# Feed-forward slabs in sequence instead of interleaved, and the transposed layer norm copied out by VectorE

## What was changed

It has two parts. In the feed-forward stages the down projection of a slab is no longer held back and interleaved with the next slab's first gates: it is issued whole, behind the slab's own ups, and the next slab's gates follow it. Gate and up loads are both put in the queue at the top of a slab. Gates and ups share the four PSUM banks 0 to 3 in turn, where gates had two and ups the other two. In the layer norm, the copy of a transposed chunk out of PSUM moves from ScalarE (`activation`, Copy) to VectorE (`tensor_copy`). Lines for debugging that are off here are left out.

```diff
@@ layer_norm_to_xn
-            em.op("scalar", lambda s, xnv=xnv, bv=bv: s.activation(xnv, bv, AF.Copy),
+            em.op("vector", lambda v, xnv=xnv, bv=bv: v.tensor_copy(xnv, bv),
                   reads=[bkey], writes=[kXN[f][c] for f in range(KC)])
@@ ffn_phase
-                    bank = (g * 4 + m4) % 2           # gates
...
-                    bank = 2 + (g * 4 + m4) % 2       # ups
...
-        pending = None
         for j in range(nsl):
...
-            gates0 = gate_emitters(j, 0, wg_sl, wg_k)
-            if pending is not None:
-                gi, di = 0, 0
-                while gi < len(gates0) or di < len(pending):
-                    if di < len(pending):
-                        pending[di]()
-                        di += 1
-                    if di < len(pending):
-                        pending[di]()
-                        di += 1
-                    if gi < len(gates0):
-                        gates0[gi]()
-                        gi += 1
-                pending = None
-            else:
-                for e in gates0:
-                    e()
-            if not (skip_gw0 and j == 0):
-                em.dma("wl", lambda sy, a=wu_sl, j=j: sy.dma_start(
-                    out=a[:].rearrange("p (k h) -> p k h", h=SLAB), in_=scr_u[:, j]),
-                    reads=[f"scrT_wup_r{r}" for r in range(HID // 128)], writes=[wu_k])
-            up_block(j, 0, wu_sl, wu_k)
-            for e in gate_emitters(j, 1, wg_sl, wg_k):
-                e()
-            up_block(j, 1, wu_sl, wu_k)
...
-            pending = down_emitters(j, wd_sl, wd_k, last=(j == nsl - 1))
-        for e in pending:
-            e()
+            if not (skip_gw0 and j == 0):
+                em.dma("wl", lambda s, a=wg_sl, j=j: s.dma_start(
+                    out=a[:].rearrange("p (k h) -> p k h", h=SLAB), in_=scr_g[:, j]),
+                    reads=[f"scrT_wgate_r{r}" for r in range(HID // 128)], writes=[wg_k])
+                em.dma("wl", lambda s, a=wu_sl, j=j: s.dma_start(
+                    out=a[:].rearrange("p (k h) -> p k h", h=SLAB), in_=scr_u[:, j]),
+                    reads=[f"scrT_wup_r{r}" for r in range(HID // 128)], writes=[wu_k])
+            for hs in range(2):
+                for g in range(4):
+                    for m4 in range(4):
+                        m = 4 * hs + m4
+                        bank = (g * 4 + m4) % 4
...
+                for g in range(4):
+                    for m4 in range(4):
+                        m = 4 * hs + m4
+                        hc = m
+                        bank = (g * 4 + m4) % 4
...
+            em.dma("wl", lambda s, a=wd_sl, j=j: s.dma_start(
+                out=a[:].rearrange("p (k h) -> p k h", h=D), in_=scr_d[:, j]),
+                reads=[f"scrT_wdown_s{j}r{r}" for r in range(D // 128)], writes=[wd_k])
             for c in range(NCH):
                 for n in range(2):
                     bank = 4 + (c * 2 + n) % 3
...
```

More of the change, by code:

```diff
@@ L581, in ffn_phase @@
         layer_norm_to_xn(prestats=prestats)
+        if tap:
+            em.dma("st", lambda g: g.dma_start(out=dbg_xn, in_=XN[:]),
+                   reads=[k for row in kXN for k in row], writes=["DBGXN"])
         nsl = NSLAB if DBG_SLABS is None else DBG_SLABS
[L583 to L589, removed]
-                    bank = (g * 4 + m4) % 2
-                    def emit(g=g, m4=m4, m=m, bank=bank, wg_sl=wg_sl, wg_k=wg_k):
+        for j in range(nsl):
+            li = 3 * j
+            slots = [(WA, "WSLOTA"), (WB, "WSLOTB")]
+            wg_sl, wg_k = slots[li % 2]
+            wu_sl, wu_k = slots[(li + 1) % 2]
+            wd_sl, wd_k = slots[(li + 2) % 2]
+            if not (skip_gw0 and j == 0):
[5 more added lines that the diff above has]
+                    reads=[f"scrT_wup_r{r}" for r in range(HID // 128)], writes=[wu_k])
+            if tap and j == 0:
+                em.dma("st", lambda g, a=wg_sl: g.dma_start(out=dbg_wa, in_=a[:]),
+                       reads=[wg_k], writes=["DBGWA"])
+            for hs in range(2):
[3 more added lines that the diff above has]
+                        bank = (g * 4 + m4) % 4
                         items = [(lambda t, k=k, m=m, g=g, wg_sl=wg_sl, bank=bank:
@@ L599, in emit @@
                         em.group("tensor", items, writes=[kPSB[bank]])
+                        if tap and j == 0 and hs == 0 and g == 0 and m4 == 0:
+                            dps = HF[:, 4096:4608]
+                            em.op("vector", lambda v, bank=bank: v.tensor_copy(
+                                dps, PSB[bank][:]),
+                                reads=[kPSB[bank]],
+                                writes=[kH[4][i] for i in range(4)], war=B_H)
+                            em.dma("st", lambda g2: g2.dma_start(out=dbg_ps, in_=dps),
+                                   reads=[kH[4][0]], writes=["DBGPS"])
@@ L600, in emit @@
                         dst = SG[:, S * m4 + 512 * g:S * m4 + 512 * (g + 1)]
-                        em.op("scalar", lambda sc, dst=dst, bank=bank:
-                              sc.activation(dst, PSB[bank][:], AF.Silu,
-                                            scale=np32(1.0 / 127.0)),
+                        em.op("scalar", lambda s, dst=dst, bank=bank:
+                              s.activation(dst, PSB[bank][:], AF.Silu,
+                                           scale=np32(1.0 / 127.0)),
@@ L604, in emit @@
                               reads=[kPSB[bank]], writes=[kSG[m4][g]],
                               war=["WGT"] + PREP_SG_KEYS)
[L606 to L613, removed]
-                    bank = 2 + (g * 4 + m4) % 2
[L615 to L628, removed]
@@ L630, in down_emitters @@
-        def down_emitters(j, wd_sl, wd_k, last):
-            ems = []
+                for g in range(4):
[3 more added lines that the diff above has]
+                        bank = (g * 4 + m4) % 4
+                        items = [(lambda t, k=k, m=m, g=g, wu_sl=wu_sl, bank=bank:
+                                  t.matmul(PSB[bank][:],
+                                           wu_sl[:, SLAB * k + 128 * m:SLAB * k + 128 * (m + 1)],
+                                           XN[:, S * k + 512 * g:S * k + 512 * (g + 1)],
+                                           start=(k == 0), stop=(k == KC - 1)),
+                                  [wu_k] + [kXN[k][4 * g + i] for i in range(4)])
+                                 for k in range(KC)]
+                        em.group("tensor", items, writes=[kPSB[bank]])
+                        dst = H[:, S * hc + 512 * g:S * hc + 512 * (g + 1)]
+                        src0 = SG[:, S * m4 + 512 * g:S * m4 + 512 * (g + 1)]
+                        em.op("vector", lambda v, dst=dst, src0=src0, bank=bank:
+                              v.tensor_tensor(dst, src0, PSB[bank][:], ALU.mult),
+                              reads=[kSG[m4][g], kPSB[bank]], writes=[kH[hc][g]],
+                              war=B_H)
@@ new lines, in ffn_phase @@
+            if tap and j == 0:
+                em.dma("st", lambda g: g.dma_start(out=dbg_sg, in_=SG[:]),
+                       reads=ALL_SG, writes=["DBGSG"])
+                em.dma("st", lambda g: g.dma_start(out=dbg_h, in_=H[:]),
+                       reads=ALL_H, writes=["DBGH"])
+            em.dma("wl", lambda s, a=wd_sl, j=j: s.dma_start(
+                out=a[:].rearrange("p (k h) -> p k h", h=D), in_=scr_d[:, j]),
+                reads=[f"scrT_wdown_s{j}r{r}" for r in range(D // 128)], writes=[wd_k])
@@ L664, in down_emitters @@
-                    ems.append(emit)
-            return ems
-        pending = None
[L668 to L672, removed]
-            if not (skip_gw0 and j == 0):
-                em.dma("wl", lambda sy, a=wg_sl, j=j: sy.dma_start(
-                    out=a[:].rearrange("p (k h) -> p k h", h=SLAB), in_=scr_g[:, j]),
-                    reads=[f"scrT_wgate_r{r}" for r in range(HID // 128)], writes=[wg_k])
-            gates0 = gate_emitters(j, 0, wg_sl, wg_k)
-            if pending is not None:
-                gi, di = 0, 0
-                while gi < len(gates0) or di < len(pending):
-                    if di < len(pending):
-                        pending[di]()
-                        di += 1
-                    if di < len(pending):
-                        pending[di]()
-                        di += 1
-                    if gi < len(gates0):
-                        gates0[gi]()
-                        gi += 1
-                pending = None
-            else:
-                for e in gates0:
-                    e()
-            if not (skip_gw0 and j == 0):
-                em.dma("wl", lambda sy, a=wu_sl, j=j: sy.dma_start(
-                    out=a[:].rearrange("p (k h) -> p k h", h=SLAB), in_=scr_u[:, j]),
-                    reads=[f"scrT_wup_r{r}" for r in range(HID // 128)], writes=[wu_k])
-            up_block(j, 0, wu_sl, wu_k)
-            for e in gate_emitters(j, 1, wg_sl, wg_k):
```

(36 more changed lines are left out.)

## The computation

```python
# x: (32, 2048, 1024); w_gate, w_up: (3072, 1024); w_down: (1024, 3072), integers -127..127
def ffn(x, w_gate, w_up, w_down):
    wg, wu, wd = w_gate / 127, w_up / 127, w_down / 127
    gate = einsum('bsd,hd->bsh', x, wg)
    up = einsum('bsd,hd->bsh', x, wu)
    return einsum('bsh,dh->bsd', silu(gate) * up, wd)

x = x + 0.5 * ffn(layernorm(x), ...)      # stage A
x = x + attn(layernorm(x), ...)           # stage B: q * (decayed running sum of v), norm, gate, Wo
x = x + 0.5 * ffn(layernorm(x), ...)      # stage C
```

## Baseline

| | |
|---|---|
| time, median of 3 runs (lowest, highest) | 7641.59 us (7484.92, 8276.07) |
| profiled execution, its own time | 7486.13 us |
| span of its slowest core (8 cores: 7463.5 to 7484.6) | 7484.6 us |
| TensorE matmul busy | 5781.3 us (77%) |
| VectorE, ScalarE busy | 2084.0 us (28%), 1474.0 us (20%) |
| chain that ended last | TensorE 68%, DMA 10%, VectorE 9%, issue 5%, ScalarE 4% |
| mean granted TensorE clock | 0.911 of full speed |

### One profiled run, no edit

The page is one execution under the profiler, slowest core; times in us unless marked ns, Lnnn a source line. Parts: engine busy times, 40 slices in busy tenths (PEclk is TensorE's granted clock), DMA queues, the critical chain, the costliest instruction groups (busy, mean ns, idle before and its releaser), DMA issues.

```text
span 7484.6 us, 80687 instructions; the slowest of 8 cores (7463.5 to 7484.6 us)
## 1 busy us (share of the span) xinstructions
PE 5781.3 (77%) x29138; PEld 2846.9 (38%) x29138; DVE 2084.0 (28%) x3929; ACT 1474.0 (20%) x2342; POOL 173.2 (2%) x112
## 2 busy tenths in 40 slices
PE   0012998785997899785997899785998799786999
PEld 0012444443443444443443344443443344443444
DVE  0012124343124114343123213444123213444113
ACT  0001212222211211322211211322211221322210
POOL 0000000000000000000000000000000000000000
PEclk9999998887998899887998899887999899887999
DMA  8732014100004000100004000100003100100001
GB/s 103 114 97 80 24 44 88 59 1 23 34 34 102 23 34 23 46 1 23 23 35 112 23 34 23 46 1 23 23 34 96 40 34 23 46 1 23 23 34 68
DMA packets 152524, 322.09 MB, mean 43 GB/s; under 512 B 112336, under 2 KB 112336, under 8 KB 140048
## 3 DMA queue, kind: packets, MB, share of 16 engines
q1 hardware_dynamic: 134016, 239.10, 9.7%
q0 software_dynamic: 18128, 77.84, 5.9%
HBM read 291.74 MB, written 88.08 MB: 51 GB/s over the span
## 4 chain that ended last, share of the span: by engine, by line
PE 68%; DMA 10%; DVE 9%; issue 5%; ACT 4%; another core or an unknown queue 3%; DVEq 1%; SPq 0%; ACTq 0%; POOL 0%; POOLq 0%
PE PSB L616 18%; PE PSB L593 18%; PE PSB L637 13%; PE PSB L739 9%; PE PSB L867 5%; PE PSB7b L570 2%; ACT XN L576 2%; DMA TSTB<-nat_g 2%; DVE STATS L541 1%; DMA TSTB<-nat_u 1%; DVE ACC L651 1%; DMA X<-x 1%; ACT ACC L860 1%; ACT TMPTM L804 1%
## 5 line engine op out<-in xcount | busy, mean ns | idle before, releaser
L626 DVE TENSOR_TENSOR H<-SG,PSB 128x512 bf16<-128x512 bf16 x768 | 528.3, 688 | 2601.1 <-PE PSB L616 2601.1
L593 PE MATMUL PSB<-XN,WA 128*128 128x512 bf16 x4096 | 931.7, 386 | 34.8 <-DMA WA<-scr_g 34.2
L616 PE MATMUL PSB<-XN,WB 128*128 128x512 bf16 x4096 | 908.9, 385 | 46.9 <-DMA WB<-scr_u 46.9
L637 PE MATMUL PSB<-WA,H 128*128 128x512 bf16 x4096 | 919.8, 383 | 29.0 <-DVE ACC L651 29.0
L602 ACT ACTIVATE SG<-PSB 128x512 bf16<-128x512 f32 x768 | 458.4, 597 | 2439.5 <-PE PSB L593 2439.5
L616 PEld LDWEIGHTS PSB<-XN,WB 128*128 128x128 bf16 x4096 | 404.8, 99 | 547.1 <-issue 77.0
L593 PEld LDWEIGHTS PSB<-XN,WA 128*128 128x128 bf16 x4096 | 404.9, 99 | 533.4 <-issue 65.2
L637 PEld LDWEIGHTS PSB<-WA,H 128*128 128x128 bf16 x4096 | 403.6, 99 | 525.2 <-issue 51.8
L570 PE MATMUL PSB7b<-IDN,TMPTM 128*128 128x128 bf16 x1536 | 194.1, 306 | 482.0 <-ACT XN L576 267.3
L651 DVE SCALAR_TENSOR_TENSOR ACC<-PSB,ACC 128x512 bf16<-128x512 f32 x512 | 352.2, 690 | 608.9 <-PE PSB L637 606.3
L593 PE MATMUL PSB<-XN,WB 128*128 128x512 bf16 x2048 | 476.8, 386 | 34.3 <-DMA WB<-scr_g 34.3
(11 more groups left out here) (95 smaller groups left out, 4018.4 us busy)
## 6 DMA issues: line engine op xcount, KB each, us to landing
WA<-scr_g SPq DMA_DIRECT2D x16, 2048.0 KB, 7.7
WB<-scr_u SPq DMA_DIRECT2D x16, 2048.0 KB, 7.5
WA<-scr_d SPq DMA_DIRECT2D x16, 2048.0 KB, 7.6
o<-X POOLq DMA_DIRECT2D x16, 2048.0 KB, 8.0
X<-x POOLq DMA_DIRECT2D x16, 1024.0 KB, 11.4
WB<-scr_g SPq DMA_DIRECT2D x8, 2048.0 KB, 7.4
WA<-scr_u SPq DMA_DIRECT2D x8, 2048.0 KB, 7.3
WB<-scr_d SPq DMA_DIRECT2D x8, 2048.0 KB, 7.4
```

What stands on the lines that cost most here:

```text
L593: t.matmul(PSB[bank][:], wg_sl[:, SLAB * k + 128 * m:SLAB * k + 128 * (m + 1)], XN[:, S * k + 512 * g:S * k + 512 * (g + 1)], start=(k == ...
L616: t.matmul(PSB[bank][:], wu_sl[:, SLAB * k + 128 * m:SLAB * k + 128 * (m + 1)], XN[:, S * k + 512 * g:S * k + 512 * (g + 1)], start=(k == ...
L626: v.tensor_tensor(dst, src0, PSB[bank][:], ALU.mult),
L637: t.matmul(PSB[bank][:], H[:, S * hc + 128 * c:S * hc + 128 * (c + 1)], wd_sl[:, D * hc + 512 * n:D * hc + 512 * (n + 1)], start=(hc == 0) ...
```

## Expected

TensorE was taken to bound the feed-forward stages, with the two weight buffers setting its gaps. From 7484.6 us, minus 265 for the boundaries, plus 50 for the layer-norm copy, it forecast 7270 us, range 7215 to 7390 us.

## Measured

Faster: a run takes 3.2% less time than it did.

The changed kernel is faster: the ratio of its times to those of the kernel before is 0.9677 (95% interval 0.9658 to 0.9696). Its profiled execution took 7237.33 us, with a span of 7235.8 us on its slowest core, against 7486.13 us and 7484.6 us before, which is 248.8 us less. Over the 8 cores the median span went from 7473.6 us to 7230.2 us (-243.4 us), and the mean granted clock from 0.911 to 0.920.

The account below looks back on a forecast made before the run.

Parts of the forecast that it names:

- the price of the copy on VectorE: Layer norm: eviction and normalisation share VectorE's queue, a chunk takes 2.75 us instead of 2.49 us; 192 chunks lose 50 us.
- the term for the waits: Feed-forward slab boundaries: removing idle time at both weight-load waits and the slow clock behind them saves 265 us.
- Both waits vanish: Slab boundaries: gate load gets some 55 us of down projection, up load 27.6 us of gates; both land in under 8 us.
- The clock's dip behind the waits vanishes with them: Matmuls after each wait return to full clock, saving 2.9 us behind the gate wait and 3.0 us in the up block.
- A boundary costs 16.6 us: Between slabs: 4.5 and 6.2 us idle plus 2.9 and 3.0 us of lowered clock, at each of 16 boundaries.
- The hand-over: Layer-norm chunk with the copy on VectorE: about 0.4 us allowed for passing work between engines, within some 2.75 us.
- The strongest way to slower: TensorE matmuls, unbroken for several hundred us, get 0.95 of full clock: 280 us more, ending at 7550 us; no separate chance.

## Looking back

### Why the prediction was right in its direction, and where it was wrong

The main cause of the measured 248.8 us is the removal of two waits for weight loads at each of the 16 boundaries between slabs. TensorE stood idle there for 162.6 us in all before and for 0.0 us after, and its clock no longer falls behind the waits, which is worth the other 70 us of the 233.1 us by which the feed-forward stages shrank. The remaining 15 us come from the layer norm. Three runs show it. The new order without the move of the copy is 227.0 us faster than the kernel before. The old interleave, only delayed by 12 down groups, waits for no load between slabs and is 223.2 us faster. And when the waits were filled with useless matmuls of TensorE, the loads landed as late as before or later, but the clock stayed at 1.00 and the kernel was 54.9 us faster.

The prediction, 7270 us within 7215 to 7390 us, took the 7484.6 us span of the profiled execution as its base, and by that base stands against 7237.33 us in the profiled execution of the changed kernel. The median over all executions, 7699.69 us (7656.07 us before), lies outside that range: no term of the sum stood for what most executions of either kernel take above the profiled one. The step of the sum that failed is the price of the copy on VectorE, put at 50 us of loss where the layer norms became 15.1 us shorter; the term for the waits was right in its mechanism and 32 us too large. Step by step:

- *Both waits vanish, because each load gets more work ahead of its first use (55 us and 27.6 us) than it takes (under 8 us).* Right. The loads take somewhat more than that, 7.5 to 8.4 us in the median, and are waited for 0.0 us.
- *The clock's dip behind the waits vanishes with them.* Right, and shown by the filled waits. The Trainium skill, page "TensorE: Matmul & The Clock Gate", section "HAM oscillation — how this bites in real kernels", describes this pattern: a wait for DMA between bursts of matmuls lets the clock fall, and the next burst begins slowly. The trace agrees: 0.71 of full speed, between the levels of 1.2 and 2.4 GHz, in the 10 us behind a wait of 4.6 us, and 1.00 where the same wait was filled.
- *A boundary costs 16.6 us, the 16 together 265 us.* Mis-sized; they gave 233.1 us, 14.6 us each. The step read one boundary, the first of a stage, and multiplied it by 16. The idle time is nearly the same at all of them (4.0 to 4.6 us and 5.6 to 6.2 us), but the dip is not. At the next boundary of the same stage of the kernel before, the chain reads (L593 gates, L637 down projection, L616 ups)

```profile
2151.41 2.77 PE PSB L593 x8
2154.18 4.26 PE PSB L637 x16
...
2231.04 7.14 DMA WB<-scr_u
2238.32 29.10 PE PSB L616 x128
```

  that is 2.77 + 4.26 - 24 x 0.216 = 1.9 us and 29.10 - 27.63 = 1.5 us of dip, where the first boundary had 2.9 and 3.0 us. The average over the 16 is 10.2 us of idle time and 4.4 us of clock.
- *The copy on VectorE costs 0.26 us a chunk, 50 us in all.* Wrong, and in its sign. The chunk is indeed one serial chain now (copy, normalisation, transposes), as the step said, and copy and normalisation had the predicted 0.69 and 0.55 us. The hand-over failed: 0.4 us is about what TensorE waits behind ScalarE's copy: in the kernel before it stands idle for 1.48 us between two chunks, of which 0.10 us lie ahead of the copy and 1.02 us are the copy, which leaves 0.36 us. Behind VectorE's normalisation it starts after 0.14 us (1783.08 - 1782.94), and VectorE starts the normalisation 0.08 us before its copy is recorded as ended (1782.40 against 1782.48). The chunk took 2.41 us and not 2.75 us, less than the 2.49 us with ScalarE, whose copy alone is 1.02 us. With ScalarE's copy put back and nothing else, the 12 layer norms took 461.8 us again, against 446.4 us. The estimate from the Trainium skill's cycle table (page "VectorE: DVE Perf Modes", section "The TRN2 errata — SBUF-src ops pay a fixed extra latency per instruction") is (120 + 1024/2) / 0.96 = 658 ns for this copy from PSUM on VectorE and (172 + 1024) / 1.2 = 997 ns on ScalarE; the traces have 692 and 1023 ns, so the order and the gap between the engines agree.
- *The strongest way to slower: the granted clock falls once the matmuls run without breaks.* It did not come. In the changed kernel's chain, gates, ups and downs of a stage follow each other for some 450 us from their first matmul, each block of 128 but the first at 27.63 us. In all 8 stages and on all 8 cores the granted clock is 1.00 from 30 us to 444 us behind the stage's first matmul. The price of this rival, 280 us, counted 24,576 matmuls of 128x512; the traces have 22,528, which at 0.95 would cost some 256 us. The Trainium skill, page "TensorE: Matmul & The Clock Gate", section "Seeing it yourself", says that a clock below the full one is to be budgeted for dense matmuls on all cores; in the profiled execution here, with all 8 cores in dense matmuls, the clock stays at 1.00, and the measurement decides.

The two errors, 32 us too much from the boundaries and 65 us too little from the layer norm, partly cancelled: 7484.6 - 265 + 50 = 7270 against 7484.6 - 233.1 - 15.1 = 7236 us.

### What to carry to other kernels

When a load can only start as an earlier reader lets go of the buffer, ask how much independent work stands between that release and the load's first use: here 10.4 us of work or more, ahead of a load of some 7.7 us, made the wait vanish, in either order of the work, and 1.73 us less work ahead of a load that was waited for cost 1.73 us more waiting. The clock behind the waits added some 40% to their idle time. Read more than one instance of a wait before multiplying it, since what follows it may differ though the wait does not. And when a step moves to another engine, take its hand-overs from a place where that engine hands over: 0.14 us behind VectorE where 0.4 us was put took the predicted loss of 0.26 us a chunk away, and the 0.08 us by which VectorE's two steps overlap made it a gain.

### What the runs showed of the hardware that was not expected

Useless matmuls can pay: 688 of them in waits that were still there made the kernel 54.9 us faster, since the clock stayed at 1.00. The size of the dip varied by a factor of two behind equal waits (29.10 us for an up block behind a wait of 5.64 us, 30.73 us behind one of 5.87 us), and no run here tells what sets it. VectorE began an instruction 0.08 us before the one ahead of it was recorded as ended, which made its two steps 1.15 us together where their rows add up to 1.23 us.
